# A fused two-layer adapter and expert kernel: three-operand VectorE steps, a one-pass bias matmul, second adapter weights on ScalarE's queue, and another order of the stages

## The edit

Five things. Small VectorE steps written as two-operand `tensor_tensor`, `tensor_scalar` or copies become `scalar_tensor_tensor`, most through a helper `two` that multiplies by 1.0 first (the wide subtractions and the layer-norm scaling stay as they were); the gate arithmetic loses one step. The adapter's first bias, added by two float32 matmuls for each group, is added by one float32r matmul against a new one-hot array that GpSimd spreads for each group. The loads of W2 leave the SyncE queue and are issued by ScalarE, four ahead of each half of its W1 copies. The constants and the table of biases get more columns and rows. ORDER is another list throughout; its first and last lines are shown.

```diff
 ORDER = """
-prepare | ohc 0 | combine1 | select | h0 0 0 | ad 0 0 | ldx 0 | ad 0 1 | h0 0 1 | ldw 0 | ad 0 2 | ohc 1
-ad 0 3 | ld_rest | ld2 0 | combine2 | h0T 0 | x1T 0 | h0 1 0 | ohl 0 | aT 0 | x1 0 | ad 1 0 | z 0 | nb 0 | ohc 2
...
+prepare | ohc 0 | h0 0 0 | ohl 0 | ad 0 0 | ad 0 1 | combine1 | ad 0 2 | ad 0 3 | ohc 1 | h0 0 1 | select
+combine2 | h0T 0 | x1T 0 | aT 0 | x1 0 | ad 1 0 | ad 1 1 | z 0 | ad 1 2 | ohl 1 | h0 1 0 | zs 0 | h0 1 1 | nb 0
...
-lgT 7 | by 2 4 | cmb 2 0 | lg 7 | out 2 1 | bst 2 2 | bT 2 6 | gate 7 | out 2 2 | bT 2 7 | gat 2 1 | gat 2 2
-cmb 2 1 | gat 2 3 | exp 7 | add 7 0 | gat 3 0 | by 2 5 | bst 2 3 | y 7 0 | gat 3 1 | bT 2 8 | bst 2 4 | bst 2 5
-gat 3 2 | by 2 6 | y 7 1 | cmb 2 2 | out 2 3 | cmb 2 3 | bT 2 9 | out 3 0 | out 3 1 | y 7 2 | gat 3 3 | gat 4 0
...
-cmb 3 3 | by 2 10 | out 5 2 | by 2 11 | gat 5 3 | add 7 5 | gat 6 0 | cmb 4 0 | gat 6 1 | out 5 3 | y 7 3
...
+y 7 0 | bT 2 9 | by 2 8 | bT 2 10 | bst 2 8 | add 7 0 | by 2 9 | bT 2 11 | bst 2 9 | cmb 2 3 | cmb 3 0 | by 2 10
+bld 2 7 | gat 2 1 | bld 2 8 | cmb 3 1 | bld 2 9 | gat 2 2 | bld 2 10 | cmb 3 2 | add 7 1 | bst 2 10 | by 2 11
...
 # SyncE: load_w2 is taken out; ScalarE, in adapter(g, quarter):
                 if quarter % 2 == 0:
...
+                    if g >= 2:
+                        act.wait_ge(mm_z, HALVES * (g - 1))
+                    for b in range(GB // 2):
+                        own = slice(b % PAIR * HID, (b % PAIR + 1) * HID)
+                        act.dma_start(w2_sb[g % 2][own, (b0 + b) // PAIR, :],
+                                      W2[bass.ds(held[b], 1), :, :].rearrange("o a n -> a (o n)")).then_inc(ld_w2[g % 2], 16)
 # TensorE, aT_
-                for j in range(PAIR):
-                    mm(here[j * HID:(j + 1) * HID, :, :], tabs[:, 3 * D:TAB].bitcast(F32),
-                       oh_lang[g % 2][:, :, :].bitcast(F32).rearrange("p (t j) s -> p t j s", j=PAIR)[:, :, j, :],
-                       start=True, stop=False, skip_group_check=True)
+                mm(here, tabs[:, 3 * D:TAB], oh_pair[g % 2][:, :, :], start=True, stop=False, skip_group_check=True)
 # GpSimd, onehot_lang
+                nc.gpsimd.tensor_copy(oh_pair[g % 2][:, :, :], is_pair[:, 0, g * TILES:(g + 1) * TILES].unsqueeze(2)
+                                      .broadcast_to([P, TILES, S])).then_inc(pool_ohp, 1)
 # VectorE
+            def two(to, a, b, op):
+                return stt(to, a, 1.0, b, ALU.mult, op)
...
-                seq(ts(n0[:, :], c, 1.0 / P, 0.49609375, ALU.mult, ALU.add))
+                seq(stt(n0[:, :], c, 1.0 / P, round_up.broadcast_to([P, E]), ALU.mult, ALU.add))
...
-                seq(tt(v1[:, 0:n4, :], v1[:, 0:n4, :], over(shift[:, :]), ALU.mult))
+                seq(two(v1[:, 0:n4, :], v1[:, 0:n4, :], over(shift[:, :]), ALU.mult))
```

More of the change, by code:

```diff
@@ L48 @@
 G4 = max(len(part) for part in PARTS) * TILES
-HEAD = P + 1 + TILES * E
-TAB = 3 * D + HID
+HEAD = P + 3 + TILES * E
+TAB = 3 * D + PAIR * HID
+PROWS = 26
 TAIL = K2 + 1 + K2 * 32
@@ L70 @@
[L70 to L99, removed]
@@ L100 @@
-lgT 7 | by 2 4 | cmb 2 0 | lg 7 | out 2 1 | bst 2 2 | bT 2 6 | gate 7 | out 2 2 | bT 2 7 | gat 2 1 | gat 2 2
-cmb 2 1 | gat 2 3 | exp 7 | add 7 0 | gat 3 0 | by 2 5 | bst 2 3 | y 7 0 | gat 3 1 | bT 2 8 | bst 2 4 | bst 2 5
-gat 3 2 | by 2 6 | y 7 1 | cmb 2 2 | out 2 3 | cmb 2 3 | bT 2 9 | out 3 0 | out 3 1 | y 7 2 | gat 3 3 | gat 4 0
-out 3 2 | bst 2 6 | by 2 7 | bst 2 7 | gat 4 1 | cmb 3 0 | out 7 0 | gat 4 2 | bT 2 10 | gat 4 3 | by 2 8
-out 3 3 | out 4 0 | add 7 1 | out 4 1 | bT 2 11 | bst 2 8 | add 7 2 | out 4 2 | cmb 3 1 | gat 5 0 | out 4 3
@@ L105 @@
-out 7 1 | by 2 9 | out 5 0 | cmb 3 2 | out 5 1 | add 7 3 | out 7 2 | bst 2 9 | add 7 4 | gat 5 1 | gat 5 2
-cmb 3 3 | by 2 10 | out 5 2 | by 2 11 | gat 5 3 | add 7 5 | gat 6 0 | cmb 4 0 | gat 6 1 | out 5 3 | y 7 3
-cmb 4 1 | add 7 6 | bst 2 10 | y 7 4 | cmb 4 2 | cmb 4 3 | out 6 0 | y 7 5 | y 7 6 | add 7 7 | out 6 1 | add 7 8
-out 6 2 | cmb 5 0 | y 7 7 | y 7 8 | cmb 5 1 | y 7 9 | gat 6 2 | add 7 9 | cmb 5 2 | add 7 10 | out 7 3 | cmb 5 3
-add 7 11 | add 7 12 | y 7 10 | cmb 6 0 | y 7 11 | y 7 12 | out 6 3 | add 7 13 | cmb 6 1 | add 7 14 | bst 2 11
@@ L110 @@
-y 7 13 | y 7 14 | cmb 6 2 | add 7 15 | gat 6 3 | y 7 15 | cmb 6 3
+prepare | ohc 0 | h0 0 0 | ohl 0 | ad 0 0 | ad 0 1 | combine1 | ad 0 2 | ad 0 3 | ohc 1 | h0 0 1 | select
+combine2 | h0T 0 | x1T 0 | aT 0 | x1 0 | ad 1 0 | ad 1 1 | z 0 | ad 1 2 | ohl 1 | h0 1 0 | zs 0 | h0 1 1 | nb 0
+gb 0 0 | gb 0 1 | ohc 2 | h0T 1 | gb 0 2 | we 0 | ohl 2 | gb 0 3 | we 1 | x1T 1 | xnT 0 | ad 1 3 | lgT 0 | ohc 3
+aT 1 | x1 1 | ad 2 0 | ad 2 1 | ltri | lg 0 | z 1 | nb 1 | we 2 | ad 2 2 | h0 2 0 | rank 0 | zs 1 | scat 0 0
@@ new lines @@
+h0 2 1 | gb 1 0 | gb 1 1 | h0T 2 | ldx 0 | gb 1 2 | gb 1 3 | ldw 0 | ld_rest | ldx 1 | we 3 | ldw 1 | exp 0
+scat 0 1 | ldw 2 | ldx 2 | ld_we | ldw 3 | zero 0 | ad 2 3 | zero 1 | ldx 3 | ldw 4 | x1T 2 | ldx 4 | xnT 1
+ldx 5 | lgT 1 | aT 2 | bld 0 0 | ohc 4 | lg 1 | scat 0 2 | x1 2 | bld 0 1 | ad 3 0 | scat 0 3 | zero 2 | ohl 3
+exp 1 | bld 0 2 | z 2 | bld 0 3 | rank 1 | ldw 5 | ad 3 1 | ad 3 2 | bld 0 4 | nb 2 | scat 1 0 | scat 1 1
+h0 3 0 | zs 2 | scat 1 2 | bld 0 5 | h0 3 1 | gb 2 0 | gb 2 1 | gb 2 2 | gb 2 3 | h0T 3 | xnT 2 | scat 1 3
@@ new lines @@
+bld 0 6 | ldw 6 | count 0 | x1T 3 | lgT 2 | ad 3 3 | h0 4 0 | aT 3 | lg 2 | x1 3 | ereg 0 0 | ldx 6 | bld 0 7
+ad 4 0 | h0 4 1 | scat 2 0 | rank 2 | ad 4 1 | bld 0 8 | bld 0 9 | bT 0 0 | z 3 | ad 4 2 | ohl 4 | h0T 4 | nb 3
+ldw 7 | by 0 0 | bT 0 1 | exp 2 | scat 2 1 | zs 3 | bst 0 0 | ohc 5 | x1T 4 | gb 3 0 | ohc 6 | gb 3 1 | ad 4 3
+bT 0 2 | by 0 1 | gb 3 2 | gb 3 3 | scat 2 2 | ycal 0 | by 0 2 | xnT 3 | ldx 7 | bst 0 1 | aT 4 | x1 4 | bT 0 3
+lgT 3 | scat 2 3 | z 4 | bT 0 4 | ad 5 0 | nb 4 | bld 0 10 | scat 3 0 | lg 3 | zs 4 | ad 5 1 | h0 5 0 | ohl 5
@@ new lines @@
+by 0 3 | bst 0 2 | ohl 6 | gb 4 0 | h0 5 1 | rank 3 | exp 3 | gb 4 1 | bT 0 5 | gb 4 2 | scat 3 1 | bld 0 11
+by 0 4 | bld 1 0 | gb 4 3 | h0T 5 | bst 0 3 | bT 0 6 | xnT 4 | x1T 5 | bld 1 1 | lgT 4 | by 0 5 | ad 5 2 | lg 4
+h0 6 0 | bT 0 7 | bst 0 4 | ad 5 3 | scat 3 2 | by 0 6 | rank 4 | gates 0 | scat 3 3 | aT 5 | scat 4 0 | bT 0 8
+scat 4 1 | ad 6 0 | ad 6 1 | bld 1 2 | bst 0 5 | by 0 7 | count 1 | scat 4 2 | x1 5 | h0 6 1 | bT 0 9 | bld 1 3
+scat 4 3 | bld 1 4 | z 5 | ad 6 2 | ad 6 3 | h0T 6 | by 0 8 | bst 0 6 | bst 0 7 | exp 4 | ohc 7 | bT 0 10
@@ new lines @@
+bst 0 8 | zs 5 | by 0 9 | nb 5 | x1T 6 | gb 5 0 | bst 0 9 | gb 5 1 | ohl 7 | bT 0 11 | by 0 10 | bst 0 10
+gb 5 2 | gb 5 3 | by 0 11 | bT 1 0 | bst 0 11 | ycal 1 | xnT 5 | bld 1 5 | out 0 0 | aT 6 | x1 6 | lgT 5
+gat 0 0 | bT 1 1 | gat 0 1 | z 6 | bld 1 6 | lg 5 | ad 7 0 | exp 5 | ad 7 1 | gat 0 2 | h0 7 0 | zs 6 | out 0 1
+ereg 1 0 | bld 1 7 | nb 6 | cmb 0 0 | h0 7 1 | cmb 0 1 | out 0 2 | rank 5 | gat 0 3 | by 1 0 | gb 6 0 | bld 1 8
+cmb 0 2 | bT 1 2 | bld 1 9 | by 1 1 | bst 1 0 | gb 6 1 | h0T 7 | cmb 0 3 | ad 7 2 | gat 1 0 | gb 6 2 | by 1 2
@@ new lines @@
+scat 5 0 | gb 6 3 | bT 1 3 | scat 5 1 | x1T 7 | bT 1 4 | bst 1 1 | xnT 6 | scat 5 2 | gat 1 1 | gates 1
+bst 1 2 | by 1 3 | bT 1 5 | lgT 6 | ad 7 3 | by 1 4 | bst 1 3 | bst 1 4 | lg 6 | scat 5 3 | bld 1 10 | scat 6 0
+bT 1 6 | aT 7 | by 1 5 | scat 6 1 | scat 6 2 | scat 6 3 | rank 6 | bld 1 11 | bst 1 5 | bT 1 7 | cmb 1 0 | x1 7
+bT 1 8 | by 1 6 | bld 1 12 | count 2 | by 1 7 | bst 1 6 | bT 1 9 | bld 1 13 | by 1 8 | bT 1 10 | bst 1 7
+bld 1 14 | z 7 | bst 1 8 | bT 1 11 | bld 1 15 | by 1 9 | exp 6 | nb 7 | bT 1 12 | bst 1 9 | gates 2 | by 1 10
@@ new lines @@
+bst 1 10 | by 1 11 | bT 1 13 | bst 1 11 | zs 7 | bT 1 14 | by 1 12 | bT 1 15 | by 1 13 | bst 1 12 | bld 2 0
+by 1 14 | ycal 2 | bld 2 1 | bst 1 13 | gb 7 0 | bld 2 2 | by 1 15 | bst 1 14 | bld 2 3 | ereg 2 0 | bT 2 0
+bst 1 15 | bT 2 1 | cmb 1 1 | cmb 1 2 | bT 2 2 | by 2 0 | bld 2 4 | by 2 1 | bst 2 0 | gb 7 1 | gat 1 2
+cmb 1 3 | bT 2 3 | by 2 2 | gb 7 2 | gb 7 3 | bst 2 1 | bT 2 4 | cmb 2 0 | by 2 3 | cmb 2 1 | bst 2 2 | xnT 7
+bld 2 5 | bT 2 5 | bst 2 3 | by 2 4 | split 7 | lgT 7 | bT 2 6 | bst 2 4 | cmb 2 2 | by 2 5 | bT 2 7 | lg 7
@@ new lines @@
+gat 1 3 | by 2 6 | bst 2 5 | bst 2 6 | bT 2 8 | gate 7 | gat 2 0 | out 0 3 | by 2 7 | exp 7 | bst 2 7 | bld 2 6
+y 7 0 | bT 2 9 | by 2 8 | bT 2 10 | bst 2 8 | add 7 0 | by 2 9 | bT 2 11 | bst 2 9 | cmb 2 3 | cmb 3 0 | by 2 10
+bld 2 7 | gat 2 1 | bld 2 8 | cmb 3 1 | bld 2 9 | gat 2 2 | bld 2 10 | cmb 3 2 | add 7 1 | bst 2 10 | by 2 11
+add 7 2 | gat 2 3 | add 7 3 | gat 3 0 | cmb 3 3 | gat 3 1 | add 7 4 | cmb 4 0 | gat 3 2 | gat 3 3 | bld 2 11
+gat 4 0 | cmb 4 1 | cmb 4 2 | gat 4 1 | out 1 0 | gat 4 2 | y 7 1 | gat 4 3 | gat 5 0 | gat 5 1 | gat 5 2
@@ new lines @@
+y 7 2 | gat 5 3 | add 7 5 | y 7 3 | gat 6 0 | gat 6 1 | cmb 4 3 | out 1 1 | y 7 4 | out 1 2 | y 7 5 | out 1 3
+out 2 0 | y 7 6 | out 2 1 | add 7 6 | out 2 2 | cmb 5 0 | add 7 7 | out 2 3 | y 7 7 | add 7 8 | out 3 0
```

(110 more changed lines are left out.)

29 lines of the change are left out of this document (16 added, 13 removed).

## What the kernel has to compute

```python
# layer 0: a weight matrix for each batch, then three products and a tanh
h = einsum('bsd,bdh->bsh', x, W[cat_ids]) + b[cat_ids]
x = x + tanh(h @ weight @ aux_weight1 @ aux_weight2 + bias)
# layer 1: an adapter chosen by language id, layer norm, two of eight experts
a = relu(einsum('bsh,bha->bsa', x, W1[lang]) + b1[lang])
z = x + einsum('bsa,bah->bsh', a, W2[lang]) + b2[lang]
n = layernorm(z) * gamma[lang] + beta[lang]
p = softmax(n @ router_w.T + router_b)
x = x + sum over the top two experts of gate_e * (n @ expert_weights[e])
```

## Baseline

| | before |
|---|---|
| median of the runs | 287.75 us |
| the profiled execution's own time | 287.67 us |
| its span in the profile | 285.8 us |
| TensorE busy | 244.9 us (86%) |
| VectorE busy | 190.2 us (67%) |
| ScalarE busy | 132.9 us (47%) |
| GpSimd busy | 151.7 us (53%) |
| mean granted TensorE clock | 0.972 of full speed |
| DMA moved | 71.86 MB |

### Profiler output for the unedited kernel

How to read it: one execution, slowest core, us unless ns; L and a number is a source line. 1 busy time by engine, 2 the same in 40 slices (tenths; PEclk the granted TensorE clock), 3 DMA queues, 4 the chain that set the end, 5 groups by cost and what they waited for, 6 DMA issues and landing times.

```text
span 285.8 us, 6492 instructions
## 1 busy us (share of the span) xinstructions
PE 244.9 (86%) x1923; PEld 197.5 (69%) x1923; DVE 190.2 (67%) x575; ACT 132.9 (47%) x296; POOL 151.7 (53%) x163
## 2 busy tenths in 40 slices
...
GB/s 207 375 275 359 312 358 179 177 369 227 248 300 136 186 360 212 375 366 347 289 151 166 241 141 227 298 256 207 240 237 263 299 274 309 290 253 189 130 183 42
DMA packets 52314, 71.86 MB, mean 251 GB/s; under 512 B 7204, under 2 KB 38692, under 8 KB 52280
## 3 DMA queue, kind: packets, MB, share of 16 engines
...
...
## 4 chain that ended last, share of the span: by engine, by line
PE 46%; DVE 13%; DMA 13%; POOL 10%; issue 7%; ACT 6%; SPq 1%; ACTq 0%; POOLq 0%; DVEq 0%
POOL w_cat L956 7%; PE bank L488 7%; DMA w_cat<-yg,yidx 7%; PE bank L682 5%; PE bank L684 4%; PE bank L683 4%; DMA yg<-y_sb 4%; PE bank L662 3%; PE bank L561 3%; PE bank L511 2%; DMA w_cat<-L0W 2%; PE bank L575 2%; PE bank L499 2%; PE bank L513 2%; PE bank L512 2%
## 5 line engine op out<-in xcount | busy, mean ns | idle before, releaser
L956 POOL DMA_INDIRECT w_cat<-yg,yidx x56 | 55.8, 997 | 33.1 <-DMA yg<-y_sb 16.9
L938 POOL DMA_INDIRECT xg<-xn,xidx x56 | 56.2, 1004 | 22.2 <-issue 14.6
L682 PE MATMUL bank<-we_hi,xd_hi 128*128 x154 | 46.5, 302 | 2.2 <-DVE xd_lo L1222 1.1
L684 PE MATMUL bank<-we_hi,xd_lo 128*128 x154 | 43.3, 281 | 0.0
L683 PE MATMUL bank<-we_lo,xd_hi 128*128 x154 | 43.3, 281 | 0.0
L919 POOL TENSOR_TENSOR x1T<-x1T,xT_sb 128x512 f32<-128x512 f32 x15 | 18.9, 1278 | 33.8 <-ACT x1T L786 33.7
L1222 DVE TENSOR_TENSOR xd_lo<-bank,xd_hi 128x512 fp32r<-128x512 f32 (+1 forms) x40 | 26.7, 668 | 14.3 <-ACT xd_hi L845 14.2
L488 PE MATMUL bank<-w_cat,xT_sb 128*64 128x256 f32 x256 | 35.4, 399 | 0.0
L859 ACT ACTIVATE y_sb<-bank 128x512 f32<-128x512 f32 (+1 forms) x40 | 23.3, 583 | 21.9 <-PE bank L684 20.7
L845 ACT ACTIVATE xd_hi<-bank 128x512 fp32r<-128x512 f32 (+1 forms) x40 | 23.4, 584 | 21.4 <-PE bank L684 11.9
L682 PEld LDWEIGHTS bank<-we_hi,xd_hi 128*128 128x128 f32 x154 | 29.0, 188 | 3.7 <-issue 3.3
...
## 6 DMA issues: line engine op xcount, KB each, us to landing
...
```

What stands on the lines that cost most here:

```text
L682: mm(here, hi, w_hi, start=(c == 0), stop=False)
L684: last = mm(here, lo, w_hi, start=False, stop=(c == K2 - 1))
L938: nc.gpsimd.indirect_dma_start(out=xg[:, :], out_offset=bass.IndirectOffsetOnAxis(ap=xidx[:, g, c, t:t + 1], axis=0), in_=xn[g % 2][:, t, ...
L956: nc.gpsimd.indirect_dma_start(out=ga[k % GRING][:, c, :], out_offset=None, in_=yg[p][:, :], in_offset=bass.IndirectOffsetOnAxis(ap=yidx[: ...
```

## Expected

TensorE, busy 86% of the span, bounds the middle; the first L0W load bounds the start, the last expert store and the work behind it the end. 287.75 - 3 - 2 - 1 + 1 + 2 = 284.8 us, range 278.5 to 291.

## On the chip

The edit cost 0.93% of the run time.

The change made the kernel slower by 0.9%: the ratio is 1.0093, with a 95% interval of 1.0059 to 1.0127, or about 290.4 us against 287.77.

What follows compares the result with a forecast made beforehand.

Steps and rivals of the forecast that it cites:

- ScalarE has room, and I charge 1 us: ScalarE's queue: 64 W2 issues at about 0.45 us, 29 us in blocks that hold up evictions, charged as 1 us lost.
- The rival case: ScalarE's issue blocks delay evictions TensorE needs, at the start and in half of sixteen halves: 291 us; slower got 0.28.
- As three-operand steps, two slow VectorE steps should lose 2.3 and 3 us, and 2 were counted: VectorE's eight-element step (978 ns) and gather-index step (1781 ns) seemed to wait for GpSimd; the new form should gain 2 us.
- The one-pass bias saves 3 us where TensorE sets the pace: First bias on TensorE: 5.2 us in 32 pieces should fall to about 2 us, gaining 3 us.
- The start loses 2 us: Start: first combine no longer fills the wait for L0W, and group 0's four copies precede the second eviction; 2 us lost.
- The end gains 1 us, since the last store goes earlier: End: two chunks of group 7 move behind the last sorted pair, so the last store goes earlier; 1 us gained.

## Afterwards

### Why the prediction was wrong

A time of 284.8 us, faster, was forecast; the change is slower by 0.9%, about 290.4 us. The main cause of the loss is the issuing of W2 on ScalarE. With 16 transfers instead of 64, the same bytes on the same queue and all else as changed (only the choice of W2 by language is left out), the ratio to the kernel before falls from 1.0093 to 0.9999: the 48 issues cost 0.9%, about 2.7 us (1.1 to 4.3 if both intervals are counted, an estimate), the whole loss. In the old ORDER and with the old instructions, moving them to ScalarE cost 5.0%, 14.3 us. As far as the two can be compared, the rest of the change hides most of that; which part of it does was not separated.

The issues aren't the larger part of the forecast's error, though. As an estimate from the runs: 5 us were counted for the new VectorE steps and the bias, and the two together gave 0.8 us in the old ORDER (at best 1.9), 4.2 too little; 1 us was counted for the issues and at least 2.7 measured, 1.7 too little. Together that is 5.9 us, about the 5.6 us from 284.8 to 290.4.

- *"ScalarE has room, and I charge 1 us."* This step failed. ScalarE was busy for 47% of the span, a share which leaves issuing out. Four issues in a row held its sequence for 2.5 us in front of W1 copies and evictions that TensorE was waiting for; 30 us of issuing lie on the changed kernel's chain of waits. The size was also low: 0.45 us was taken from stores at a fixed address, while these take 0.49 us each, and 0.64 with the register steps between them, 41 us for 64. The rival case, blocks in front of evictions that TensorE needs and 291 us, was the right picture, and slower got too small a chance (0.28). That its 291 is so near to 290.4 is partly luck: it charges the issues some 7 us and keeps the gains, while the issues cost less and the gains did not come.
- *As three-operand steps, two slow VectorE steps should lose 2.3 and 3 us, and 2 were counted.* This failed too, and it was the cause that was wrong. With the new instructions in the old ORDER the step on eight elements still waited 2.60 us once, and the step of the gather index went from 1781 to 2012 ns on average. The waits belong to the time at which GpSimd does its two additions (2.50 us), not to the form of VectorE's step. In the new ORDER they moved to other steps: one that was left alone went from 345 to 982 ns on average, and with one W2 transfer for each half it was another one, 2.50 us beside 2.51. The guess that they waited for GpSimd was right; that another form would escape was not. The Trainium skill, "SBUF — State Buffer", section "Who interferes with whom", says that a VectorE instruction with two SBUF inputs contends with a GpSimd instruction that reads SBUF. The traces agree, with 2.60 us beside 2.50, and a three-operand step with a column of constants has two such inputs. The form of before had one input from SBUF and two numbers and lasted 2.59 us all the same, so that rule alone doesn't explain it.
- *The one-pass bias saves 3 us where TensorE sets the pace.* The mechanism was right and the size nearly so: its matmuls went from 5.2 to 2.9 us of busy time. Yet all new instructions together, in the old ORDER, gave 0.9973 with an interval of 0.9933 to 1.0013, at best 1.9 us, though TensorE's busy time fell by 5.1 us in the traces. The saving was not found in the end time; where it was lost was not tested.
- *The start loses 2 us.* It did, and more, but not for good. With one transfer for each half the first group's layer-0 result is evicted at 32.64 us instead of 29.72, the third group's at 74.87 instead of 69.61; the last sorted tiles are evicted from 247.60 us on, against 247.57. So the middle gave the lag back in that execution, which at 284.64 us was the shortest of its ten; no trace shows how it goes in an execution near the median, 287.07 us.
- *The end gains 1 us, since the last store goes earlier.* It did not go earlier in the changed kernel: it left at 257.21 us, against 248.72 before; with one transfer for each half it left at 248.02. What follows its landing took 31.3 us in the changed kernel and 32.9 before. That is one execution of each, and no run tests this term alone.

Not settled is what the new ORDER is worth by itself. With W2 back on SyncE under it the kernel took 298.94 us at one set of places and 293.11 at another, where eight issues take SyncE over 5 us and TensorE then waits up to 4.5 us for tiles. Both are slower than the 290.4 us with W2 on ScalarE, so putting W2 back was no cure at the places tried; fewer issues were.
